# Sparse attention and quantized feed-forward: one loop over slots, five tiles apart, in place of two loops

### What is the reference?

```python
def attn(x):                                   # x: 4 x 1024 x 256
    q, k, v = x @ Wq.T + bq, x @ Wk.T + bk, x @ Wv.T + bv
    scores = jnp.einsum('bqe,bke->bqk', q, k)
    topk_vals, topk_idx = jax.lax.top_k(scores, 32)
    sparse = jnp.zeros_like(scores).at[b_idx, s_idx, topk_idx].set(topk_vals)
    attn = sparse / (sparse.sum(axis=-1, keepdims=True) + 1e-10)
    return jnp.einsum('bqk,bke->bqe', attn, v)

def fp4_linear(x, w):                          # both rounded to a grid of 8 magnitudes,
    return quant(x) @ quant(w).T               # one scale for every 16 elements

def ffn(x):                                    # 256 -> 704 -> 256
    h = jax.nn.silu(fp4_linear(x, w_gate)) * fp4_linear(x, w_up)
    return fp4_linear(h, w_down)

x = layernorm(x + linear_attention(x))         # L0
x = layernorm(x + mixture_of_8_experts(x))     # L0
x = layernorm(x + attn(x))                     # L1
x = layernorm(x + ffn(x))                      # L1
```

### What does the change do?

The two loops become one of 40 slots. In slot t each engine works on attention tiles t+1 to t-3 and on the feed-forward of tiles e+1 to e-3 around e = t-5, operations of both interleaved in one order. Slots 0 to 4 thus hold attention without products of the feed-forward, slots 5 to 31 both, slots 33 to 36 the feed-forward of the last tiles. The buffers ha, hm, hq, hscale and hqT become single; silu is written over tanh. The scores have one pair of banks in place of two, gate and up one bank each and are made in two halves of 352 columns; the transposes of the rounded h and x share the banks of the attention's transposes, y shares that of the attention's output. The twelve weight tiles are transposed in slots 0 to 3, three in each, instead of one in each of slots 6 to 17.

```diff
-    FIRST_W = 6
+    W_SLOT = 3
+
+    LAG = 5
+    SLOTS = NT + LAG + 3
...
-        ha, hm, hq = sb("ha", [P, 2, FF]), sb("hm", [P, 2, FF]), sb("hq", [P, 2, FF])
-        hscale = sb("hscale", [P, 2, FF // QB])
-        xqT, hqT = sb("xqT", [P, 2, KD, P]), sb("hqT", [P, 2, NKF, P])
...
+        ha, hm, hq, hscale = g.ffn["ha"], g.ffn["hm"], g.ffn["hq"], g.ffn["hscale"]
+        tanh, h, pre = g.ffn["tanh4"], g.ffn["h4"], g.ffn["pre4"]
+        hqT = sb("hqT", [P, NKF, P])
...
+        score_ps = bank("score_ps", SEQ)
+
+        turn_ps = [bank(f"turn3_ps{k}") for k in range(2)]
+
+        out_ps = bank("out_ps")
+        y_ps = out_ps[:, 0:DM]
+        gate_ps, up_ps = bank("gate4_ps"), bank("up4_ps")
+
+        w_ps = [gate_ps, up_ps]
...
+            for t in range(SLOTS):
+
+                one(t, t - LAG, lambda n: 0 <= t - n < NT, lambda n: 0 <= t - LAG - n < NT)
...
-                def scale_h(t, s, part):
+                def scale_h(t, part):
                     if part == 0:
-                        dve.wait_ge(h_done, t + 1)
-                        if not (isinstance(t, int) and t < 2):
-                            dve.wait_ge(hq_done, t - 1)
+                        dve.wait_ge(h_done, t * 2 + 2)
+                        if t:
+                            dve.wait_ge(hq_done, t)
                     else:
                         dve.wait_ge(h_step, t * 3 + part)
-                    op = scaled(part, h[:, :], ha[:, s, :], hscale[:, s, :], hover, FF)
+                    op = scaled(part, h[:, :], ha[:, :], hscale[:, :], hover, FF)
                     op.then_inc(h_scaled if part == 3 else h_step, 1)
...
+                def silu_gate(t, a):
+                    dve.wait_ge(tanh_done, t * 2 + a + 1)
+                    nc.vector.scalar_tensor_tensor(out=tanh[:, a, :], in0=tanh[:, a, :], scalar=1.0,
+                                                   in1=gate_ps[:, 0:HALF], op0=ALU.add,
...
+                def one(t, e, attends, feeds):
+                    x, y, s = e + 1, e - 2, (e - 2) % 2
+                    if attends(1):
+                        search(t - 1, 2)
+                    if attends(2):
+                        total_of(t - 2, 2)
+                    if attends(0):
+                        search(t, 0)
+                    if feeds(2):
+                        finish(y, s, 0)
+                    if attends(1):
+                        remove(t - 1, 2)
+                    if attends(3):
+                        moments(t - 3, 0)
+                    if feeds(0):
+                        silu_gate(e, 0)
+                    if attends(0):
+                        remove(t, 0)
+                    if feeds(0):
+                        times_up(e, 0)
+                    if feeds(-1):
+                        round_x(x, 0)
+                    if feeds(2):
+                        finish(y, s, 1)
+                    if feeds(-1):
+                        round_x(x, 1)
+                    if attends(3):
+                        moments(t - 3, 1)
+                    if feeds(-1):
+                        round_x(x, 2)
+                    if feeds(2):
+                        finish(y, s, 2)
+                    if feeds(-1):
+                        round_x(x, 3)
+                    if feeds(2):
+                        finish(y, s, 3)
+                    if attends(1):
+                        search(t - 1, 3)
+                    if feeds(0):
+                        silu_gate(e, 1)
+                    if feeds(-1):
+                        round_x(x, 4)
+                    if feeds(0):
+                        times_up(e, 1)
+                    if feeds(-1):
+                        round_x(x, 5)
+                    if feeds(0):
+                        scale_h(e, 0)
+                    if feeds(-1):
+                        round_x(x, 6)
+                    if feeds(0):
+                        scale_h(e, 1)
+                    if attends(1):
+                        total_of(t - 1, 0)
+                    if feeds(0):
+                        scale_h(e, 2)
+                    if attends(0):
+                        search(t, 1)
+                    if feeds(0):
+                        scale_h(e, 3)
+                    if attends(1):
+                        remove(t - 1, 3)
+                        total_of(t - 1, 1)
+                    if attends(0):
+                        remove(t, 1)
+                    if feeds(2):
+                        centre(y, s)
+
+                slots(one)
...
+                def round_h(t, part):
+                    if part == 0:
+                        pool.wait_ge(h_size, t + 1)
+                        nc.gpsimd.tensor_scalar(hm[:, :], hm[:, :], FLOOR * CARRY, None, ALU.max).then_inc(pool_step, 1)
+                        return
+                    pool.wait_ge(pool_step, t * 3 + part)
+                    if part == 1:
+                        nc.gpsimd.tensor_tensor(ha[:, :], ha[:, :], hm[:, :], ALU.add).then_inc(pool_step, 1)
+                    elif part == 2:
+                        nc.gpsimd.tensor_tensor(ha[:, :], hm[:, :], ha[:, :], ALU.subtract).then_inc(pool_step, 1)
+                    else:
+                        if t:
+
+                            pool.wait_ge(x_turned, t + 2)
+                        nc.gpsimd.tensor_tensor(by_block(hq[:, :]), by_block(ha[:, :]),
+                                                spread_out(hscale, P, FF // QB), ALU.mult).then_inc(hq_done, 1)
+
+                def one(t, e, attends, feeds):
+                    if feeds(1):
+                        round_h(e - 1, 0)
+                    if attends(3):
+                        residual(t - 3)
+                    if attends(2):
+                        select(t - 2)
+                    if feeds(1):
+                        round_h(e - 1, 1)
+                        round_h(e - 1, 2)
+                    if attends(3):
+                        spread_attended(t - 3)
+                    if feeds(1):
+                        round_h(e - 1, 3)
+                    if feeds(2):
+                        spread(e - 2)
...
+                        before = (h_sets, x_sets)[k](slot)
+                        if before:
+                            pe.wait_ge((hT_done, xT_done)[k], before)
...
+                    if has_x:
+                        pe.wait_ge(xq_done, x_no + 1)
+                        for d in range(KD):
+                            mm = nc.tensor.transpose(turn_ps[1][:, (2 + d) * P:(3 + d) * P],
+                                                     xq[:, d * P:(d + 1) * P], g.ident[:, :])
+                    mm.then_inc(x_turned, 1)
...
+                def product(t, a, w, ps, free, full):
+                    if t == 0 and a == 0:
+                        pe.wait_ge(w_kept, NW)
+                    else:
+                        pe.wait_ge(free, t * 2 + a)
                     for d in range(KD):
-                        mm = nc.tensor.transpose(turnx_ps[:, d * P:(d + 1) * P], xq[:, d * P:(d + 1) * P],
-                                                 g.ident[:, :])
-                    mm.then_inc(x_turned, 1)
-
-                def product(t, s, w, ps, free, full):
+                        mm = nc.tensor.matmul(ps[:, 0:HALF], xqT[:, t % 2, d, :], w[:, d, a * HALF:(a + 1) * HALF],
+                                              start=(d == 0), stop=(d == KD - 1))
+                    mm.then_inc(full, 1)
...
+                def one(t, e, attends, feeds):
+                    if feeds(2):
+                        down(e - 2, t)
+                    if feeds(0):
+                        pe.wait_ge(xT_done, e + 1)
+                        product(e, 0, gateT, gate_ps, silu_done, gate_full)
+                        product(e, 0, upT, up_ps, h_done, up_full)
+                    if attends(-1):
+                        score(t + 1, 0)
+                    if attends(2):
+                        turn(t - 2, t)
+                    if feeds(0):
+                        product(e, 1, gateT, gate_ps, silu_done, gate_full)
+                        product(e, 1, upT, up_ps, h_done, up_full)
+                    elif attends(-1):
+                        score(t + 1, 1)
+                    if attends(2):
+                        weigh(t - 2, t)
+                    if feeds(-1) or feeds(1):
+                        turn_hx(t)
+                    if feeds(0) and attends(-1):
+                        score(t + 1, 1)
+                    for n in range(t * W_SLOT, min(t * W_SLOT + W_SLOT, NW)):
+                        turn_weight(n)
...
+                def one(t, e, attends, feeds):
+                    if attends(2):
+                        mark(t - 2)
+                    if feeds(0):
+                        tanh_of(e, 0)
+                    if attends(-1):
+                        keep_scores(t + 1, 0)
+                    if attends(2):
+                        turn(t - 2)
+                    if feeds(0):
```

(293 more changed lines are left out.)

75 lines of the change are left out of this document (11 added, 64 removed).

### What did one profiled run look like?

The page is one execution under the profiler, slowest core; times in us unless marked ns, Lnnn a source line. Parts: engine busy times, 40 slices in busy tenths (PEclk is TensorE's granted clock), DMA queues, the critical chain, the costliest instruction groups (busy, mean ns, idle before and its releaser), DMA issues. The chain is left out here.

```text
span 1887.5 us, 31404 instructions
## 1 busy us (share of the span) xinstructions
PE 1738.3 (92%) x11050; PEld 1477.7 (78%) x11050; DVE 1329.7 (70%) x2912; ACT 820.8 (43%) x1361; POOL 1094.5 (58%) x877
## 2 busy tenths in 40 slices
PE   4999999999789999999999995898888887999997
PEld 3888888888789999999999994775555555666665
DVE  4576666676546666666666532849999998888884
ACT  5332333341156666666666311543444443344442
POOL 2344444454489898898988500103444444888886
PEclk9999999999999999999999998899999998999999
DMA  3001100013475655656556792300000000000000
GB/s 123 12 24 46 46 30 28 35 35 110 153 224 204 211 189 201 211 201 211 192 199 216 268 353 73 112 23 1 1 0 1 1 1 1 1 23 12 12 23 23
DMA packets 53567, 180.66 MB, mean 96 GB/s; under 512 B 7414, under 2 KB 27510, under 8 KB 38358
## 3 DMA queue, kind: packets, MB, share of 16 engines
q1 hardware_dynamic: 46982, 161.49, 25.4%
q0 software_dynamic: 6480, 17.83, 2.5%
HBM read 155.96 MB, written 24.42 MB: 96 GB/s over the span
## 5 line engine op out<-in xcount | busy, mean ns | idle before, releaser
L1770 POOL TENSOR_TENSOR up_lo<-up_raw,up_hi 128x1024 fp32r<-128x1024 f32 x120 | 283.9, 2394 | 4.4 <-ACT up_hi L1577 4.3
L1709 DVE SCALAR_TENSOR_TENSOR silu<-tanh,gate_ps 128x512 f32<-128x512 f32 x120 | 82.6, 688 | 130.6 <-ACT tanh L1623 130.6
L1487 PE MATMUL up_ps<-x_hi,up_hi 128*128 128x256 f32 x480 | 142.4, 297 | 8.2 <-DVE h_lo L1662 5.7
L2470 PE MATMUL out_ps<-v,keptT 128*128 128x256 f32 x512 | 125.8, 402 | 16.3 <-ACT keptT L2591 16.3
L1777 POOL TENSOR_TENSOR down_lo<-down_raw,down_hi 128x2048 fp32r<-128x2048 f32 x30 | 138.6, 4621 | 0.7
L1505 PE MATMUL y_ps<-down_hi,h_hi 128*128 128x256 f32 x480 | 138.0, 288 | 0.0
L1487 PE MATMUL gate_ps<-x_hi,up_hi 128*128 128x256 f32 x480 | 135.8, 283 | 1.5 <-DVE x_lo L1656 1.5
L1509 PE MATMUL y_ps<-down_hi,h_lo 128*128 128x256 f32 x480 | 135.5, 282 | 0.0
L1490 PE MATMUL up_ps<-x_hi,up_lo 128*128 128x256 f32 x480 | 135.4, 282 | 0.0
L1489 PE MATMUL up_ps<-x_lo,up_hi 128*128 128x256 f32 x480 | 135.2, 282 | 0.0
L1490 PE MATMUL gate_ps<-x_hi,up_lo 128*128 128x256 f32 x480 | 135.2, 282 | 0.0
(11 more groups left out here) (414 smaller groups left out, 5255.1 us busy)
## 6 DMA issues: line engine op xcount, KB each, us to landing
up_raw<-in_gupT SPq DMA_DIRECT2D x66, 1024.0 KB, 5.5
down_raw<-in_downT SPq DMA_DIRECT2D x33, 1024.0 KB, 4.9
y_back<-by_token SPq DMA_DIRECT2D x8, 1024.0 KB, 5.4
xs<-dispatch SPq DMA_DIRECT2D x30, 260.0 KB, 2.7
up_one<-in_gupT SPq DMA_DIRECT2D x6, 1024.0 KB, 7.1
xT<-in_xT SPq DMA_DIRECT2D x8, 512.0 KB, 3.7
xin<-in_x SPq DMA_DIRECT2D x8, 512.0 KB, 3.5
up_two<-in_gupT SPq DMA_DIRECT2D x4, 1024.0 KB, 7.5
```

Of the source, the lines that this page charges most:

```text
L1487: nc.tensor.matmul(out, up_hi[:, m, cols], x_hi[:, d, :], start=(d == 0), stop=False)
L1770: nc.gpsimd.tensor_tensor(up_lo[:, tiles, :], up_raw[:, n * G * PIECE:(n + 1) * G * PIECE].rearrange("p (m n) -> p m n", m=G), up_hi[:, ti ...
L2470: mm = nc.tensor.matmul(out_ps[:, 0:DM], keptT[:, n, :], g.v[:, n * B + t % B, :], start=(n == 0), stop=(n == NC - 1))
```

### What were the times without the change?

| what | value |
|---|---|
| time, median of 3 (lowest, highest) | 1889.17 us (1887.87, 1890.5) |
| the profiled execution: time, span | 1889.55 us, 1887.5 us |
| TensorE busy over the span | 92% |
| VectorE busy over the span | 70% |
| GpSimd busy over the span | 58% |
| ScalarE busy over the span | 43% |
| first search of the last stage starts | 1268.38 us |
| mean of a VectorE product, 128x704 silu, 128x256 xq | 887 ns, 407 ns |

### What did the forecast say?

Nearly full VectorE and TensorE, plus waits, were taken to bound shared slots at 17.9 us. From the first search at 1268.4 us, terms of 51, 483, 13, 44 and 22 us gave 1881 us, range 1862 to 1906.

### Did it help?

Run time went down by 1.2%.

The changed kernel takes 1866.54 us (median of 4; 1865.53 to 1867.97) against 1889.34 us before: a ratio of 0.988, 95% interval 0.9863 to 0.9897, 22.8 us faster. The forecast was faster, 1881 us; the measured time lies inside its range, but the gain is 2.8 times the 8 us forecast (1889.2 to 1881 us). The span is 1864.8 us (1887.5 before).

The account below looks back on a forecast made before the run.

Parts of the forecast that it names:

- Both engines nearly full, VectorE first: Shared slots: VectorE needs 17.0 us plus about 0.3 us for products in halves, TensorE 17.1 us; both nearly full.
- I add 0.6 us of waits and put a slot at 17.9 us: Shared slots: waits added because both engines are full, saving 0.6 us in each of 27 slots, 16 us.
- The 0.3 us that the forecast added: VectorE in a shared slot: extra for products in two halves, estimated from 887 ns at 704 columns and 407 at 256.
- the 483 us forecast for the 27 slots: Shared slots of attention and feed-forward: 27 at 17.9 us each, 483 us in all.
- The ends: Slots outside the 27 shared ones: 51 us at the start, then 13, 44 and 22 us; may give back or win some.
- The forecast's counter-case: Shared banks and single buffers tie VectorE, TensorE and GpSimd into one loop: slot 19 us, time 1911 us; slower given 0.30.
- the forecast's chain: Slots 33 to 36: GpSimd's 7.0 us rounding plus about 4 us scaling precede the next tile's scaling; 11 us each, 44 us.
- The start: Slots 0 to 4: half a tile of attention, four whole ones, 6 us for weights and first input; about 51 us.

### Why was the prediction right in direction and too small?

**The main cause of the measured 22.8 us** is 27 slots that hold one tile of attention and one of feed-forward, in 16.86 us each on average (16.90 in the steady ones), where the two loops took 9.89 + 8.59 = 18.48 us for a tile: 27 x 1.62 = 43.7 us. VectorE, busy for 83% of the old feed-forward loop, is busy for 99.9 to 100% of these slots. The other five tiles' worth of work, at both ends, takes 141.6 us of the stage, against 5 x 18.48 + 27.7 = 120.1 us before (27.7 us is what the old stage of 619.1 us had beyond 32 x 18.48): 21.5 us given back. The difference, 22.2 us, agrees with the 22.4 us between the two stages in the traces (619.1 and 596.7 us). That the shared slots bring it, and not the new buffers, was shown by setting the feed-forward 36 slots behind the attention with all else unchanged: 2080.7 us, 193 us slower than the old kernel.

**Both engines nearly full, VectorE first: right.** The forecast put VectorE's work at 17.0 us a slot, or 17.3 us with products in halves, and TensorE's at 17.1 us; with the two so close, it could hardly tell which comes first. With half of the product with v left out (1859.4 us), TensorE's busy share fell by 9 points and the slot stayed at 16.90 us. With searches over half of the columns (1843.0 us), VectorE had 2.1 us less to do, and the slot fell only to 16.35 us, with TensorE busy for 100%. With both (1805.3 us) the slot fell to 15.07 us. So VectorE sets 16.9 us, and TensorE's own bound is 16.35 us, 0.75 us below the forecast.

**The step that failed: "I add 0.6 us of waits and put a slot at 17.9 us".** No wait of VectorE shows in the steady slots: its busy share is 99.9 to 100%. The 0.3 us that the forecast added for making gate and up in two halves of 352 columns is too large as well. By the means of the records (504 + 511 ns twice, for 887 + 888 ns) the halves cost 0.26 us more, but VectorE's records overlap: from start to start the four halves take 1.71 us of a slot, and two operations over 704 columns would take about 1.6 us (an estimate: from the start of ha, and of the reduction of h, to the start of the next operation it is 0.78 and 0.80 us). Against the 483 us forecast for the 27 slots, 455 us were measured, 28 us less: 16 us of it are the waits (27 x 0.6 us), the other 12 us lie in VectorE's own work, 17.3 us in the forecast and 16.86 us measured. The ends took back 12 us of that, and the time lies 1.7 us above the span, so the forecast missed the time by 14 us.

**Why no waits, with shared banks and single buffers.** Taking 1.7 us of work from TensorE in a slot (the product with v, 3.62 to 1.89 us) left VectorE's slot the same to 0.01 us, so no wait for TensorE was on its path. The forecast's counter-case, a slot of 19 us because shared banks and single buffers tie the engines into one loop, needed such waits. The likely reason that there are none is the order on VectorE, which puts other work between most steps and the one that needs their answer; no run changed the order in the shared slots, so this is not shown. In slots of 15.07 us VectorE did wait, 0.2 us for hq.

**The ends: the sum was low by 12 us, and one term had half of the mechanism.** Slots 33 to 36, with products of the feed-forward alone, were forecast at 11 us each, set by GpSimd's rounding of h in a single buffer. They took 14.65, 13.95, 13.69 and, for the last, which rounds no further input, 9.62 us: 13.0 us on average. In slot 33 the forecast's chain does set the length: VectorE waits 1.56 us for the rounded h, and from one rounding's last step to the next it is 14.66 us (1785.47 to 1800.13), because GpSimd has the attention's last selection (2.31 us) and smaller steps between, which the forecast left out. Within slot 34 the chain passes to another loop, which the forecast did not have: TensorE makes the old tile's down product (4.71 us) before gate and up, VectorE's steps to xq come behind them, and the next down product waits for the copy of xq; from one down product to the next it is 13.68 us. With the feed-forward 36 slots behind the attention, such slots take a steady 13.65 us and the chain has no GpSimd in it. With down behind gate and up, and the sum with y later on VectorE, the slot of that kernel fell to 11.23 us, and then VectorE did wait for the rounded h. So the 11 us was a true bound of the rounding alone, but the second one.

**The start: 54.3 us for 51.** In slot 4 VectorE waits 5.33 us for ScalarE's absolute value of the first input, and 1.32 us with half of the product with v left out. The chain into that wait runs over GpSimd's selection, which starts behind ScalarE's copies of the last weight tiles, the attention's transposes (1.97 us), the scores and ScalarE's copy of these. From 1310 to 1318 us the granted clock is 0.79; with half of the product left out it is 1.00 there and the same transposes take 1.09 us. How much of the wait the early weights cost was not tried alone.

### What carries over to other kernels?

When two loops have different limits, add up each engine's work in a joint slot: in this case the largest sum was the slot's length, and a margin for waits was not needed. Add up from start to start or by busy shares, not by the means of records. Look for the second-largest sum too (here 16.35 us under 16.90 us), for it says how far a cut in the first engine pays. An order made for the full slots can be a serial loop in the slots at the ends, so those are costed from their own chain, with all that each engine still does there, not from the slowest engine or one buffer.

### What did the runs show of the hardware?

TensorE's clock is lower where TensorE waits. In the shared slots the granted clock is 1.00 and the down product of 12 matmuls takes 2.95 us. With the feed-forward 36 slots behind the attention, TensorE waits 1.94 us for xq and 0.83 us more ahead of each down product, the granted clock is 0.88 on average over 100 us, and the same product takes 4.67 us, while gate and up right behind it take 1.45 and 1.35 us as in the shared slots. So the lower clock costs about 1.7 us of that slot of 13.65 us (an estimate, 4.67 less 2.95 us). The product in a shared slot, and a window of the kernel with the parts kept apart:
```profile
1605.65 2.95 PE L2559 MATMUL out_ps<-w_downT,hqT 128*128 128x256 f32 x12
```
```profile
1900.00:2000.00 100.00, 80.66 (x271) 52.24 (x270) 55.67 (x167) 29.07 (x67) 53.49 (x38) 0.88 0.03 11
```
The Trainium skill, page "TensorE: Matmul & The Clock Gate", Part 1, names two states of the clock, 1.2 and 2.4 GHz, set by how busy the engine has been. The mean of 0.88 fits a mix of the two levels, and so does the time of the product.

VectorE's records overlap. In the slot from 1608.53 us, 39 records add up to 19.78 us while the slot lasts 16.90 us with no idle time, so a sum of mean durations would have put the slot 2.9 us too long; the distance from start to start, or the busy share of a window, is the measure. The Trainium skill, page "Perfetto Trace Analysis", section "DVE / Act Engine Instruction", fits this: there a record ends only once the writes are acknowledged.
